# Row sums of the adjacency as two more columns of h, and b_proj added to x in the mix stage

## The diff under test

`h` gets two more columns (D + 2 = 1026, three times 342): ones in its high part, zeros in its low part. A source tile's product is three banks of 342 columns, and the row sum is column 1024, in the third bank. `x1`, `neg` and `pos_x` become 1026 wide, and VectorE and ScalarE read the three banks as three pieces of 342. The separate matmuls with `ones_h` go. `x_plus` works on `x1m` in the mix stage, no longer on `x1`; `gnn_shift` waits for the load of `x1`, and `mix` waits for `x_plus`. The columns are set once (`pad_set`), and buffers from 80 KB on lie 128 bytes further.

```diff
+    DH = D + 2
+    TH = DH // 3
-        h = [at(f"h{p}", 40 + 20 * p, [P, NT, D], F16) for p in range(2)]
+        h = [at(f"h{p}", 40 + 20.0625 * p, [P, NT, DH], F16) for p in range(2)]
-        x1 = [at(f"x1{u}", 95 + 4 * u, [P, D], F32) for u in range(2)]
+        x1 = [at(f"x1{u}", 95 + 4.0625 * u, [P, DH], F32) for u in range(2)]
...
+        def thirds(u):
+            return ps[:, 3 * u:3 * u + 3, 0:TH]
+        def in_thirds(row):
+            return row[:, :].rearrange("p (b n) -> p b n", b=3)
...
             def x_plus(t, u):
-                pool.wait_ge(x1_ld[u], 16 * (t // 2 + 1))
-                pool.tensor_tensor(x1[u][:, :], x1[u][:, :], bproj_b[:, :], ALU.add).then_inc(xp_ready, 1)
+                pool.wait_ge(x1m_ld[u], 16 * (t // 2 + 1))
+                pool.tensor_tensor(x1m[u][:, :], x1m[u][:, :], bproj_b[:, :], ALU.add).then_inc(xp_ready, 1)
...
+            for u in range(2):
+                pool.memset(x1[u][:, D:DH], 0.0).then_inc(pad_set, 1)
             for t in range(NT):
                 if t + 1 < NT:
                     adj_high(t + 1, (t + 1) % 2)
                 if t + 2 < NT:
                     load_counts(t + 2, t % 2, 1)
+            for t in range(NT):
                 x_plus(t, t % 2)
...
-                act.activation(neg[:, :], banks(3 * u, 2), ACT.Relu, scale=rsum[:, u, 2:3]).then_inc(gnn_free, 1)
+                act.activation(in_thirds(neg), thirds(u), ACT.Relu, scale=rsum[:, u, 2:3]).then_inc(gnn_free, 1)
...
                 for k in range(NT):
                     lhs = [adj[u][p][:, k, :] for p in range(2)]
-                    split_mm(pe, [ps[:, 3 * u + b, :] for b in range(2)], lhs,
-                             [[h[p][:, k, b * HALF:(b + 1) * HALF] for p in range(2)] for b in range(2)], k == 0, k == NT - 1)
-                    for p in range(2):
-                        mm = pe.matmul(ps[:, 3 * u + 2, 0:2], lhs[p], ones_h[:, :], start=(k == 0 and p == 0), stop=(k == NT - 1 and p == 1),
-                                       skip_group_check=True)
+                    mm = split_mm(pe, [ps[:, 3 * u + b, 0:TH] for b in range(3)], lhs,
+                                  [[h[p][:, k, b * TH:(b + 1) * TH] for p in range(2)] for b in range(3)], k == 0, k == NT - 1)
...
+            for p in range(2):
+                dve.memset(h[p][:, :, D:DH], 1.0 - p).then_inc(pad_set, 1)
...
-                link(dve.tensor_scalar(rsum[:, u, 0:1], ps[:, 3 * u + 2, 0:1], H_UP, H_UP * EPS_GNN, ALU.mult, ALU.add))
+                link(dve.tensor_scalar(rsum[:, u, 0:1], ps[:, 3 * u + 2, D - 2 * TH:D - 2 * TH + 1], H_UP, H_UP * EPS_GNN, ALU.mult, ALU.add))
...
-                dve.wait_ge(xp_ready, t + 1)
-                dve.scalar_tensor_tensor(pos_x[:, :], banks(3 * u, 2), rsum[:, u, 1:2], x1[u][:, :], ALU.mult, ALU.add).then_inc(pos_ready_x, 1)
+                dve.wait_ge(x1_ld[u], 16 * (t // 2 + 1))
+                dve.wait_ge(pad_set, 4)
+                dve.scalar_tensor_tensor(in_thirds(pos_x), thirds(u), rsum[:, u, 1:2], in_thirds(x1[u]), ALU.mult, ALU.add).then_inc(pos_ready_x, 1)
...
             def mix(t, u, i, s):
...
-                dve.wait_ge(x1m_ld[u], 16 * n)
+                dve.wait_ge(xp_ready, t + 1)
```

More of the change, by code:

```diff
@@ L64, in build @@
     SLOTS = (TOPK * N + NE * (P - 1)) // P
-    assert NT == 10 and KD == 8 and F == HALF and D == 2 * HALF and SLOTS == 27 and ER <= HALF
+    assert DH == 3 * TH and NT == 10 and KD == 8 and F == HALF and D == 2 * HALF and SLOTS == 27 and ER <= HALF
     assert WIN * SPLIT == P and PACK * COLS <= HALF and NW <= P and NW % 2 == 0 and EP >= ET
@@ L84, in build @@
         ones_f = sb("ones_f", [P, P], F32)
-        ones_h = sb("ones_h", [P, 2], F16)
         zero_h = sb("zero_h", [P, HALF], F16)
@@ L153, in build @@
         KB = 1024
-        assert base + 188 * KB <= nc.sbuf_usable_end
+        assert base + 188 * KB + P <= nc.sbuf_usable_end
         def at(name, kb, shape, dt):
-            return nc.alloc_sbuf_tensor_at(name, shape, dt, offset=base + int(kb * KB))
+            return nc.alloc_sbuf_tensor_at(name, shape, dt, offset=base + int(kb * KB) + (P if kb >= 80 else 0))
         xt = [at(f"xt{p}", 20 * p, [P, KD, NP], F16) for p in range(2)]
-        h = [at(f"h{p}", 40 + 20 * p, [P, NT, D], F16) for p in range(2)]
+        h = [at(f"h{p}", 40 + 20.0625 * p, [P, NT, DH], F16) for p in range(2)]
         w_sb = [[at(f"w{s}{p}", 132 + 16 * s + 8 * p, [P, KD, HALF], F16) for p in range(2)] for s in range(2)]
@@ L185, in build @@
         adj = [[at(f"adj{u}{p}", (178, 90)[u] + 2.5 * p, [P, NT, P], F16) for p in range(2)] for u in range(2)]
-        x1 = [at(f"x1{u}", 95 + 4 * u, [P, D], F32) for u in range(2)]
-        neg = at("neg", 103, [P, D], F32)
-        pos_x = at("pos_x", 107, [P, D], F32)
+        x1 = [at(f"x1{u}", 95 + 4.0625 * u, [P, DH], F32) for u in range(2)]
+        neg = at("neg", 103.125, [P, DH], F32)
+        pos_x = at("pos_x", 107.1875, [P, DH], F32)
         qt = [at(f"qt{p}", 40 + 20 * p, [P, KD, NP], F16) for p in range(2)]
@@ L237, in build @@
         wgt_ready = sem("wgt_ready"); adj_hi = sem("adj_hi"); adj_done = sem("adj_done")
-        gnn_done = sem("gnn_done"); gnn_free = sem("gnn_free"); neg_exp = sem("neg_exp"); xp_ready = sem("xp_ready"); pos_ready_x = sem("pos_ready_x")
+        gnn_done = sem("gnn_done"); gnn_free = sem("gnn_free"); neg_exp = sem("neg_exp"); xp_ready = sem("xp_ready"); pad_set = sem("pad_set"); pos_ready_x = sem("pos_ready_x")
         dve_g = sem("dve_g"); x1_ready = sem("x1_ready"); lnw_ld = sem("lnw_ld"); pool_k = sem("pool_k")
@@ L363, in wait_alone @@
                 value = e.to_reg(value)
-                e.wait_ge(const_set, 20)
+                e.wait_ge(const_set, 19)
             e.wait_ge(s, value)
@@ L407, in _ @@
             for u in range(2):
-                sp.dma_start(x1[u][:, :], x[u * P:(u + 1) * P, :]).then_inc(x1_ld[u], 16)
+                sp.dma_start(x1[u][:, 0:D], x[u * P:(u + 1) * P, :]).then_inc(x1_ld[u], 16)
             def gnn_io(t, u, n, load):
                 sp.wait_ge(x1_ready, t + 1)
-                sp.dma_start(x1_dram[ds(t * P, P), :], x1[u][:, :]).then_inc(x1_st[u], 16)
+                sp.dma_start(x1_dram[ds(t * P, P), :], x1[u][:, 0:D]).then_inc(x1_st[u], 16)
                 if load:
                     sp.wait_ge(x1_st[u], 16 * n)
-                    sp.dma_start(x1[u][:, :], x[ds((t + 2) * P, P), :]).then_inc(x1_ld[u], 16)
+                    sp.dma_start(x1[u][:, 0:D], x[ds((t + 2) * P, P), :]).then_inc(x1_ld[u], 16)
             with sp.Fori(0, NT // 2 - 1) as i:
@@ L526, in _ @@
             pool.memset(ones_f[:, :], 1.0).then_inc(const_set, 1)
-            pool.memset(ones_h[:, :], 1.0).then_inc(const_set, 1)
             pool.memset(zero_h[:, :], 0.0).then_inc(const_set, 1)
@@ L915, in _ @@
         def _(pe):
-            pe.wait_ge(const_set, 20)
+            pe.wait_ge(const_set, 19)
             pe.sem_inc(xt_done, 4)
@@ L1092, in _ @@
             pe.wait_ge(alrow_ready, 1)
+            pe.wait_ge(pad_set, 2)
             for t in range(NT):
@@ L1327, in indices @@
                 dve.wait_ge(const_ld, 16 * 6)
-                dve.wait_ge(const_set, 20)
+                dve.wait_ge(const_set, 19)
                 link(dve.tensor_copy(rows_f[:, :, :], rows_i[:, :, :]))
```

## What the kernel has to compute

```python
xn = layernorm(x)
# graph attention
h = xn @ W
e = exp(-leaky_relu((h @ a_l)[src] + (h @ a_r)[dst], 0.1))
rowsum = segment_sum(e, src)
gnn = elu(segment_sum(e[:, None] * h[dst], src) / (rowsum[:, None] + 1e-5))
# linear attention, 16 heads, with its own projection
mix = attention(xn) @ w_proj.T + b_proj
x = x + gnn + mix
# mixture of 8 experts, two for each node
x = x + experts(layernorm(x))
```

## Where the time went without the edit

| | |
|---|---|
| time, median of 3 runs (lowest to highest) | 1277.48 us (1276.37 to 1279.5) |
| the profiled execution: its time, its span in the trace | 1275.33 us, 1273.8 us |
| TensorE busy, whole span | 1200.0 us (94%) |
| VectorE busy, whole span | 791.1 us (62%) |
| graph stage, 427.7 to 562.7 us: TensorE busy, VectorE busy, granted clock | 134.77 us, 111.55 us, 1.00 |
| graph stage: TensorE's waits for `adj` from VectorE | 0.2 us in all |
| graph stage: a run of line 1482 (VectorE, `gnn_elu`), 128x1024, from 555.57 us with no addition of GpSimd beside it | 1.23 us |
| mix stage: line 1615 (VectorE, `x2m`), ten runs, first and last start | 701.6 and 816.2 us |
| mix stage: VectorE's waits for the mix matmuls before line 1615 | 46.8 us in 9 waits |

### Profiler output for the unedited kernel

The page is one execution under the profiler, slowest core; times in us unless marked ns, Lnnn a source line. Parts: engine busy times, 40 slices in busy tenths (PEclk is TensorE's granted clock), DMA queues, the critical chain, the costliest instruction groups (busy, mean ns, idle before and its releaser), DMA issues.

```text
span 1273.8 us, 19927 instructions
## 1 busy us (share of the span) xinstructions
PE 1200.0 (94%) x6583; PEld 636.3 (50%) x6584; DVE 791.1 (62%) x1351; ACT 376.2 (30%) x553; POOL 203.4 (16%) x180
## 2 busy tenths in 40 slices
PE   5899999999999999998999999858999999999994
PEld 3444565566654544444544555544444454444552
DVE  6875576637752599947786545455855747647542
ACT  5432233212322122312253322214432533324310
POOL 2400010001100233310000000010332213323211
PEclk9999999989998999999999999859999999999998
DMA  6301121212121234321122445319958658575221
GB/s 233 123 25 58 42 72 42 79 35 64 58 65 35 75 110 142 124 76 48 38 70 83 165 165 161 115 61 357 330 181 273 230 173 310 177 256 194 94 95 51
DMA packets 63689, 161.93 MB, mean 127 GB/s; under 512 B 9594, under 2 KB 10410, under 8 KB 63632
## 3 DMA queue, kind: packets, MB, share of 16 engines
q1 hardware_dynamic: 49648, 113.19, 26.5%
q0 software_dynamic: 13984, 48.00, 11.1%
HBM read 128.76 MB, written 34.22 MB: 128 GB/s over the span
## 4 chain that ended last, share of the span: by engine, by line
PE 77%; DVE 8%; DMA 7%; issue 3%; ACT 2%; POOL 1%; DVEq 0%; SPq 0%; POOLq 0%; ACTq 0%
PE ps L290 23%; PE ps L291 22%; PE ps L293 22%; DMA xg<-xf_scratch,slot_sb 4%; PE ps L986 3%; DVE ew L345 1%; PE ps L1205 1%; PE ps L1161 1%; DMA acc<-out,slot_sb 1%; PE ps L1151 1%; PE ps L1039 1%; PE ps L1112 1%; DVE acc L1726 1%; DMA eb<-in_b 1%; DVE y_sb L1723 1%
## 5 line engine op out<-in xcount | busy, mean ns | idle before, releaser
L290 PE MATMUL ps<-w,xt 128*128 128x512 f16 x480 | 183.3, 382 | 0.0
L291 PE MATMUL ps<-w,xt 128*128 128x512 f16 x480 | 182.9, 381 | 0.0
L293 PE MATMUL ps<-w,xt 128*128 128x512 f16 x480 | 182.9, 381 | 0.0
L291 PE MATMUL ps<-ew,xgt 128*128 128x512 f16 x368 | 141.0, 383 | 0.0
L290 PE MATMUL ps<-ew,xgt 128*128 128x512 f16 x368 | 141.0, 383 | 0.0
L293 PE MATMUL ps<-ew,xgt 128*128 128x512 f16 x368 | 110.2, 381 | 0.0
L633 POOL DMA_INDIRECT xg<-xf_scratch,slot_sb x23 | 56.6, 2461 | 321.9 <-issue 293.1
L870 ACT ACTIVATE ga<-ga 128x512 f32<-128x512 f32 x23 | 14.5, 630 | 217.9 <-DVE ga L1737 217.9
L293 PEld LDWEIGHTS ps<-w,xt 128*128 (+1 forms) x480 | 47.2, 98 | 57.5 <-issue 1.6
L290 PE MATMUL ps<-h,adj 128*128 128x512 f16 x200 | 75.3, 377 | 0.3 <-DVE adj L1466 0.2
L1737 DVE SCALAR_TENSOR_TENSOR ga<-ps,eb 128x512 f32<-128x512 f32 x23 | 15.9, 690 | 96.1 <-PE ps L293 93.1
(11 more groups left out here) (274 smaller groups left out, 2286.7 us busy)
## 6 DMA issues: line engine op xcount, KB each, us to landing
est<-in_W1a SPq DMA_DIRECT2D x64, 256.0 KB, 7.0
est<-in_W1b SPq DMA_DIRECT2D x64, 256.0 KB, 7.7
est<-in_W SPq DMA_DIRECT2D x32, 512.0 KB
stage<-in_wqkv SPq DMA_DIRECT2D x48, 256.0 KB, 2.7
cnt<-cnt_scratch POOLq DMA_DIRECT2D x10, 640.0 KB, 5.2
cnt_scratch<-cnt_sb POOLq DMA_DIRECT2D x26, 240.0 KB, 2.7
x_in<-in_x SPq DMA_DIRECT2D x10, 512.0 KB, 4.5
x<-in_x SPq DMA_DIRECT2D x10, 512.0 KB, 3.3
```

The source lines that it names most:

```text
L290: pe.matmul(o, lhs[0], rhs[n][0], start=first, stop=False, skip_group_check=True)
L291: pe.matmul(o, lhs[0], rhs[n][1], start=False, stop=False, skip_group_check=True)
L293: mm = pe.matmul(o, lhs[1], rhs[n][0], start=False, stop=last, skip_group_check=True)
```

## Forecast, written ahead of the run

The prediction took TensorE to set the pace in the graph stage, with VectorE keeping up once the addition left. The sum was 1277.5 us less 4.5, 1273.0 us, with a range from 1269.0 to 1277.3 us.

## On the chip

New time over old: 0.9944, so faster.

The kernel after the change takes 1268.15 us (median of 8 runs, 1267.54 to 1271.75) against 1276.92 us (8 runs, 1270.91 to 1279.50) before it. The ratio of the compared runs is 0.9944, with a 95% interval of 0.9923 to 0.9966: some 7 us, between 4.3 and 9.8. The profiled execution took 1268.11 us, its span is 1266.5 us. A later comparison gave 0.9956 (0.9940 to 0.9972).

What follows compares the result with a forecast made beforehand.

Steps and rivals of the forecast that it cites:

- The term: Graph stage: nine 342-column matmuls replace eight in each block, saving 3.5 to 5 us over 100 blocks, likeliest 4.5.
- VectorE would have become the limit: Graph stage: VectorE's 13.21 us tile would soon limit; without the addition about 11.2 us, TensorE limiting at about 13.0 us.
- The mix stage cost nothing: Mix stage: the addition, 2.36 us a tile, comes back; nothing expected on the path, perhaps a little at the first tile.
- The strongest way that I named to a slower kernel: Mix stage: addition slows VectorE 2 us in each of ten tiles on the path, ending at 1293 us; slower chance 0.06.
- a gain of more than 0.3%: Whole kernel: faster by more than the 0.3% bound, 3.8 us, chance 0.58; within it 0.36, slower 0.06.

## Looking back

### Why the prediction was right, and what it did not see

The prediction was 4.5 us less, 1273.0 us, from the matmuls of the graph stage alone, with 1269.0 to 1277.3 us as its range. On the scale of the 1277.48 us that it started from, the measured ratio of 0.9944 is 1270.3 us: faster, as forecast, and by more. (The median of the runs themselves, 1268.15 us, lies 0.9 us below that range; but five more runs of the kernel before beside them averaged 1274.5 us, so the old time had been taken high as well.)

**The main cause is the matmuls of the graph stage: 3.8 us.** The stage, from its first matmul to the next stage's, takes 131.07 us in the place of 134.84. Two more traces at full clock agree: 134.87 us for a kernel with the matmuls of before, 131.07 us for one with those of the change. The two matmuls with the column of ones, four columns in all, took 0.054 us a block: with them left out of 90 of the 100 blocks the stage fell to 130.00 us. Nine matmuls of 342 columns take 1.311 us where six of 512 took 1.295 (from those 130.00 us, less the ten pairs left), so of the 5.4 us of 100 blocks 1.6 go back. The columns hardly change; what is saved is the time that a matmul takes beyond its columns, and the narrow pair had almost nothing else (by the rate of the 512-column ones its four columns are 0.002 us). The Trainium skill, page "TensorE: Matmul & The Clock Gate", section "Wait — 56ns, not 53.3ns?", gives start-to-start as columns at 2.4 GHz plus about 2.5 ns, and never below about 25 ns. By it an estimate is 1.305 us for nine of 342 and 1.345 us for the eight of before, 4.0 us in 100 blocks; the traces, 1.311 and 1.346 us, agree within 6 ns.

**The term was a little too large.** I took 4.5 us as likeliest in a range of 3.5 to 5, with the cost of a matmul of 342 columns between 0.145 us, by the rate of the 512-column ones, and 0.146 us, by the rate of 160-column ones. It measured 0.1456 us. The true term, 3.8 us, was near the lower bound.

**VectorE would have become the limit, as I argued.** The argument was that VectorE's tile of 13.21 us would be longer than TensorE's of about 13.0 us with the new matmuls, unless GpSimd's addition left this stage. With the three banks but the addition left in the graph stage, VectorE's tile stayed at 13.22 us, against 13.11 us of the whole change, and the stage took 133.1 us. With the addition moved and the old matmuls the stage did not shorten (135.4 us): moving it gains nothing by itself, and 1.2 to 2.0 us of the stage beside the new matmuls, 2.0 against the trace at full clock and 1.2 against one as slow at the start. The device time does not show it: three banks with the addition left took 0.9946 of the kernel before, the whole change 0.9944. What the addition costs is that VectorE's last step of a tile (line 1482 of before) takes 3.27 us beside it, 1.23 us without it. The Trainium skill, "GPSIMD Engine Reference", section "1. Specifications", says that GpSimd shares its SBUF interfaces with VectorE and contends with instructions of two SBUF inputs. This line has two, and agrees.

**The mix stage cost nothing, as forecast:** the first and last start of its x2m line stayed 114.6 us apart with the addition there (114.6 or 114.7 us in all traces). The strongest way that I named to a slower kernel was that the addition lengthens a VectorE step by 2 us in each mix tile. It did happen to a small routing step, 1.75 us for 0.16 in seven of ten tiles, but off the path: VectorE's waits for the mix matmuls only fell from 46.8 to 35.7 us.

**What the prediction did not have: the rest of the gap, 3.4 us by the ratio (between 0.5 and 6).** The forecast gave its largest chance, 0.58, to a gain of more than 0.3%, which is 3.8 us as well. That the measured gain is clear of that, 4.3 to 9.8 us, is owed to this rest and not to the step that was reasoned; so far it was luck. (A later comparison of the same two kernels gave 5.6 us, 3.6 to 7.6.) Two things were found there. Ahead of the graph stage the traces differ by up to 4.2 us (the stage starts at 427.7 and 425.1 us in two traces of the same kernel before, and at 423.5 to 427.1 us in the others). In the two traces of the kernel before half of their difference of 2.6 us arises behind a stand of TensorE of 2.9 us: the granted clock, 0.50 after it, was back at 1.00 at 400.1 us in one and at 403.1 us in the other. The same program did both, so this difference is not the change's. In the experts, one store of GpSimd takes 1.80 or 6.34 us with the old program and 1.01 us with the new one, in which GpSimd's later instructions stand one place further, in the new place as it is called here. Cutting one memset in two in the kernel before, and nothing else, brought it to 1.01 us; giving one memset of the changed kernel to VectorE brought it back to 1.80 and 6.34. A store of 6.34 us goes with some 7 us more in the experts: 435.0 against 427.9 us in two traces of the kernel before. With the old place a packet of the instruction queue moves 1.0 to 1.4 us behind the end of the sum that the store waits for; with the new one both packets have moved ahead of that end, the first some 12 us ahead. The Trainium skill, "Runtime: NRT & Kernel Launch", section "Instruction fetch mechanics", says that an engine's instructions are fetched in blocks, and that a branch out of the blocks held stalls it for a fetch. The packets fit a fetch that comes too late with the old place; that they are GpSimd's, and that the store waits for them, was not shown.

**What this is worth in the median stays open.** The change with one memset given to VectorE, which puts the old place back, took 0.9965 and 0.9978 of the kernel before on two chips, about what 3.8 us are (0.9970). The whole change took 0.9944 and 0.9956. Yet the new place alone, without the change, took 0.9998 and 0.9993, with intervals that hold at most 2 and 3 us. So the step from 3.8 us to the measured gain is not explained: the store's length is shown in the traces, its worth in the times is not, and a further cause is not excluded.

### What to carry to other kernels

A matmul of a few columns is not free: two of two columns cost 0.054 us together here, so columns that ride along in wider matmuls are worth a look wherever the same weights are used. When such a gain makes one engine faster, check the period of the next one: here VectorE had 0.24 us a tile to spare at the old pace, less than the matmuls gained, and needed the addition out of its way. And before a few microseconds are credited to a change, take a second trace of the kernel before: here the start of one stage moved by 2.6 us, and another stage's length by 7 us.

### What the hardware showed that was not expected

- One more instruction early in GpSimd's program, a memset at 6.7 us, took a store of 1.80 or 6.34 us, some 990 us later, to 1.01 us. The same program showed 1.80 us in one execution and 6.34 in another; why is open. In the two traces with 1.80 us the graph stage had begun at 427.1 us or later, in the four with 6.34 us at 425.2 us or earlier.
- In ten of the eleven traces every ninth indirect transfer of GpSimd in the experts takes 5.4 us where the others take 1 to 2 us, with one exception: the one that follows the seventh store takes 1.44 to 1.92 us. Where the seventh store takes 6.34 us, it is the one just ahead of that exception, and 5.3 us above its 1.01 us elsewhere.
- Beside GpSimd's addition a VectorE instruction that moves one column takes 1.75 us for 0.16, as one of 1024 columns takes 3.27 us for 1.23.
